# Sums and next-block similarities issued in turns, with differences and blend weights one step ahead of the blends

**Profile.** One profiled execution on the slowest core, in us unless ns is written; L12 is line 12 of the kernel. 1 busy time (PEld: TensorE's weight loads), 2 busy tenths in 40 slices (PEclk: granted clock), 3 DMA queues, 4 the chain that ended last, 5 costly groups with the idle time before them and its releaser, 6 DMA issues.

```text
span 3811.0 us, 95152 instructions
## 1 busy us (share of the span) xinstructions
PE 3768.6 (99%) x26742; PEld 3431.7 (90%) x26742; DVE 3636.3 (95%) x9299; ACT 3134.6 (82%) x8259; POOL 2235.2 (59%) x2539
## 2 busy tenths in 40 slices
PE   9899999999999999999999999999999999999988
PEld 9899999999999999999999999999999999999966
DVE  7899999999999999999999999999999999999987
ACT  5688888888888888888888888888888888888888
POOL 0465666656666565666656666566665656656554
PEclk9999999999999999999999999999999999999999
DMA  5566766667666666666667666676666666666654
GB/s 152 158 217 207 222 216 218 218 211 222 215 216 215 214 220 216 217 218 215 219 206 226 215 216 218 210 223 217 218 218 211 221 215 216 215 214 221 215 168 164
DMA packets 376728, 803.24 MB, mean 211 GB/s; under 512 B 49200, under 2 KB 49792, under 8 KB 376704
## 3 DMA queue, kind: packets, MB, share of 16 engines
q1 hardware_dynamic: 279168, 537.28, 46.1%
q0 software_dynamic: 97536, 265.68, 20.3%
HBM read 533.02 MB, written 269.75 MB: 211 GB/s over the span
## 4 chain that ended last, share of the span: by engine, by line
PE 91%; ACT 2%; DVE 2%; issue 1%; DMA 0%; DVEq 0%; POOL 0%; ACTq 0%; POOLq 0%
PE conv_ps L668 23%; PE sim_bank L633 22%; PE conv_ps L673 12%; PE yt_ps L621 11%; PE xt_ps L651 11%; PE sum_bank L564 6%; PE sum_bank L566 6%; ACT square L406 1%; DVE blend L531 1%; ACT y_hi L389 1%; DVE found L513 0%; DMA blend<-centre_table,rows 0%; ACT alpha L411 0%; DVE top L509 0%; ACT result L381 0%
## 5 line engine op out<-in xcount | busy, mean ns | idle before, releaser
L351 POOL DMA_INDIRECT blend<-centre_table,rows x1923 | 1882.2, 979 | 551.8 <-issue 529.0
L633 PE MATMUL sim_bank<-class_t,stage 128*128 128x80 f32 x7792 | 934.1, 273 | 0.9 <-DVE class_t L457 0.5
L633 PEld LDWEIGHTS sim_bank<-class_t,stage 128*128 128x128 f32 x7792 | 911.8, 192 | 1.9 <-issue 0.8
L531 DVE SCALAR_TENSOR_TENSOR blend<-blend,alpha,image 128x256 f32<-128x256 f32 x2048 | 856.8, 476 | 17.6 <-ACT alpha L411 17.6
L668 PE MATMUL conv_ps<-y_hi,w_hi 128*128 128x512 f32 x2048 | 858.4, 419 | 9.1 <-ACT y_hi L389 9.1
L406 ACT ACTIVATE square<-blend 128x256 bf16<-128x256 f32 x2048 | 831.1, 427 | 14.8 <-DVE blend L487 13.6
L381 ACT ACTIVATE result<-conv_ps,bias 128x512 f32<-128x512 f32 x1024 | 648.6, 685 | 231.6 <-PE conv_ps L673 231.5
L668 PE MATMUL conv_ps<-y_hi,w_lo 128*128 128x512 f32 x2048 | 810.1, 396 | 0.0
L423 ACT ACTIVATE image<-xt_ps 128x1024 f32 (+1 forms) x495 | 508.1, 1026 | 339.6 <-PE xt_ps L651 338.1
L497 DVE TENSOR_TENSOR y_lo<-yt_ps,y_hi 128x512 fp32r<-128x512 f32 x1024 | 658.8, 685 | 12.7 <-ACT y_hi L389 12.6
L472 DVE TENSOR_TENSOR x_lo<-xt_ps,x_hi 128x1024 fp32r<-128x1024 f32 x495 | 606.0, 1224 | 35.0 <-ACT x_hi L427 14.2
(11 more groups left out here) (81 smaller groups left out, 4031.7 us busy)
## 6 DMA issues: line engine op xcount, KB each, us to landing
out_dram<-result SPq DMA_DIRECT2D x512, 512.0 KB
stage<-in_x_dram SPq DMA_DIRECT2D x496, 512.0 KB, 4.7
blend<-centre_table,rows POOLq DMA_INDIRECT x1923, 3.6
blend<-in_x_dram SPq DMA_DIRECT2D x16, 512.0 KB, 3.7
blend<-centre_table,index POOLq DMA_INDIRECT x93, 2.8
centre_table<-centre POOLq DMA_DIRECT2D x16, 80.0 KB, 2.0
blend<-in_L_conv_fc_w_dram SPq DMA_DIRECT2D x1, 256.0 KB, 4.2
blend<-in_L_conv_centroids_dram SPq DMA_DIRECT2D x1, 80.0 KB, 2.0
```

Of the source, the lines that this page charges most:

```text
L351: pool.indirect_dma_start(blend[:, u, t, :], None, table, bass.IndirectOffsetOnAxis(place[:, t:t + 1], 0)).then_inc(s_gather[u], 16)
L531: last = nc.vector.scalar_tensor_tensor(blend[:, slot, t], blend[:, slot, t], alpha[:, u % 2, t:t + 1], place[:, t], ALU.mult, ALU.add)
L633: last = nc.tensor.matmul(sim_of(b, j, u)[:, t, :], stage_of(b, u)[:, k, t * P:(t + 1) * P], class_t[:, k, :], start=(k == 0), stop=(k == ...
```

**Timings so far.**

| | before |
|---|---|
| median of 3 runs | 3809.45 us (3808.92 to 3809.93) |
| profiled execution | 3812.82 us, span 3811.0 us |
| granted TensorE clock | 0.998 of full speed |
| TensorE matmul busy | 3768.6 us, 99% |
| TensorE weight load busy | 3431.7 us, 90% |
| VectorE busy | 3636.3 us, 95% |
| ScalarE busy | 3134.6 us, 82% |
| GpSimd busy | 2235.2 us, 59% |
| chain that ended last | PE 91%, ACT 2%, DVE 2%, issue 1% |

**Reference program.**

```python
sim = einsum('bchw,nc->bnhw', normalize(features), normalize(centroids))
idx = argmax(sim, axis=1)                       # nearest of 80 classes for each pixel
mask = one_hot(idx, 80)
sum_x = einsum('bnhw,bchw->bnc', mask, features)
cent = sum_x / max(count, 1)                    # mean of each class, for each image
delta = einsum('bnhw,bnc->bchw', mask, cent) - features
alpha = exp(-mean(delta ** 2, axis=1))
x = features + alpha * delta
out = relu(einsum('bchw,oc->bohw', x, fc_w) + fc_b)
```

**Change tried.** On TensorE a step now runs: the transposes of the blended block, the transposes of block i, then the sums of block i-1 in turns with the similarities of block i+1 (one sum product, one similarity product), then the convolution. The similarities are thus taken one step ahead of their block, and the input block has to be loaded by then. The mask has two places. On VectorE a step now runs: x_lo, mask, blends, y_lo, the maximum of block i+1, the differences, the search for the index of block i+1. Before, it was x_lo, differences, y_lo, maximum, search, mask, blends. The differences and the weights alpha of a block are taken in the step before its blend (lag 33 blocks, and not 34), with ScalarE's squares and exponential at the end of its step. At the first step of an image the counts are taken between the second and the third of the four blends. Stores are issued ahead of a later load in the queue's program order. The first and the last steps keep orders of their own.

```diff
--- before.py
+++ after.py
@@ -32,6 +32,7 @@
+    DELTA = BLOCKS + 1
...
@@ -59,7 +60,7 @@
-        mask = sb("mask", [P, T, N], FP32R)
+        mask = sb("mask", [P, 2, T, N], FP32R)
...
@@ -196,6 +201,15 @@
+        def taken(b, j, u):
+            return live(b, j, u, 0) and live(b, j, u, CONV + 1)
+        def takes(b, j, u):
+            last = isinstance(b, int) and b == B - 1 and isinstance(j, int) and j == GROUPS - 1 and u == U - 1
+            return live(b, j, u, 0) and live(b, j, u, CONV) and not last
...
+            def weigh(b, j, u, lag):
+                n = nth(b, j, u) - lag
+                slot = (u - lag) % U
+                act.wait_ge(s_delta, done(n))
+                halves = 2 if lag == BLEND else 1
+                for half in range(halves):
+                    part = slice(half * T // halves, (half + 1) * T // halves)
+                    for t in range(part.start, part.stop):
+                        nc.scalar.activation(square[:, t], blend[:, slot, t], ACT.Square,
+                                             accum_out=distance[:, slot % 2, t:t + 1]).then_inc(s_dist, 1)
+                    act.wait_ge(s_dist, done(n, T) - T + part.stop)
+                    if half == 0 and behind(b, j, u, lag + 2):
+                        act.wait_ge(s_y, done(n - 2))
+                    nc.scalar.activation(alpha[:, slot % 2, part], distance[:, slot % 2, part], ACT.Exp,
+                                         scale=-1.0 / C).then_inc(s_alpha, 1)
...
+                if taken(b, j, u):
+                    keep_index(b, j, u)
...
+                    if not taken(b, j, u):
+                        keep_index(b, j, u)
+                    if live(b, j, u, DELTA):
+                        weigh(b, j, u, DELTA)
...
+            def differences(b, j, u, lag, place):
+                slot = (u - lag) % U
+                group_of = (b * GROUPS + j) - RING_GROUPS + (u - lag + RING) // U
+                dve.wait_ge(s_gather[slot], landed(T * (group_of + 1) - 1))
+                dve.wait_ge(s_kept, done(nth(b, j, u) - lag))
+                nc.vector.tensor_tensor(blend[:, slot], blend[:, slot], kept(place), ALU.subtract).then_inc(s_delta, 1)
...
+            def rests(b, j, u):
+                n = nth(b, j, u) - CONV
+                if behind(b, j, u, CONV + 1):
+                    dve.wait_ge(s_conv, done(n - 1, OC))
+                for k in range(KC):
+                    dve.wait_ge(s_y_hi, done(n, KC) - KC + k + 1)
+                    nc.vector.tensor_tensor(y_lo[:, k], yt_ps[:, k], y_hi[:, k].bitcast(FP32),
+                                            ALU.subtract).then_inc(s_y_lo, 1)
+            def maximum(n, tile, copied):
+                dve.wait_ge(s_sim, done(n))
+                if copied:
+                    dve.wait_ge(s_index, done(n - 1))
+                nc.vector.reduce_max(top[:, :], tile, AX_X).then_inc(s_top, 1)
+            def search(n, tile):
+                dve.wait_ge(s_const, 5)
+                dve.wait_ge(s_top, done(n))
+                for t in range(T):
+                    last = nc.vector.max_index(found[:, t, :], top[:, t:t + 1].to_broadcast([P, 8]), tile[:, t, :])
+                last.then_inc(s_found, 1)
...
-                    if behind(b, j, u, 1):
-                        dve.wait_ge(s_sum, done(i - 1))
-                    nc.vector.tensor_tensor(mask[:, :, :], order[:, :, :], per_class(found[:, :, 0]), ALU.is_equal).then_inc(s_mask, 1)
+
+                    if behind(b, j, u, 2):
+                        dve.wait_ge(s_sum, done(i - 2))
+                    nc.vector.tensor_tensor(mask[:, u % 2], order[:, :, :], per_class(found[:, :, 0]), ALU.is_equal).then_inc(s_mask, 1)
...
+                        if t == T // 2 and closes(b, j, u):
+                            counts(b, j, u)
                         last = nc.vector.scalar_tensor_tensor(blend[:, slot, t], blend[:, slot, t], alpha[:, u % 2, t:t + 1],
                                                               place[:, t], ALU.mult, ALU.add)
                     last.then_inc(s_y, 1)
+                if live(b, j, u, CONV) and (live(b, j, u, 0) or entry(b, j, u)):
+                    rests(b, j, u)
+
+                late = isinstance(j, int) and j == 0 and u == 1
+                if takes(b, j, u):
+                    maximum(i + 1, sim_ps, True)
+                    if late:
+                        search(i + 1, sim_ps)
+                if live(b, j, u, 0) and live(b, j, u, DELTA):
+                    differences(b, j, u, DELTA, delta_place(b, j, u))
+                if takes(b, j, u) and not late:
+                    search(i + 1, sim_ps)
...
+            def add_to_sums(u, first, t, part):
+                return nc.tensor.matmul(sum_ps if part is x_hi else sum_ps[:, 0:C], mask[:, (u + 1) % 2, t, :], part[:, t, :],
+                                        start=(first and t == 0 and part is x_hi), stop=False, skip_group_check=True)
+            def before_sums(b, j, u):
+                i = nth(b, j, u)
+                first = isinstance(j, int) and j == 0 and u == 1
+                if first and behind(b, j, u, BLOCKS):
+                    pe.wait_ge(s_centre, b)
+                pe.wait_ge(s_mask, done(i - 1))
+                pe.wait_ge(s_lo, done(i - 1))
+                return first
...
+            def similarity(tile, place, t, k):
+                return nc.tensor.matmul(tile[:, t, :], place[:, k, t * P:(t + 1) * P], class_t[:, k, :],
+                                        start=(k == 0), stop=(k == KC - 1))
...
-                if live(b, j, u, 0):
+                if live(b, j, u, 0) and not taken(b, j, u):
...
-                if not alone(b, j, u) and not closes(b, j, u):
-                    sums(b, j, u)
...
-                if alone(b, j, u):
+                turned = takes(b, j, u) and not closes(b, j, u)
+                if not turned and not (closes(b, j, u) and not alone(b, j, u)):
                     sums(b, j, u)
+                if takes(b, j, u):
+                    if turned:
+                        first = before_sums(b, j, u)
+                    pe.wait_ge(s_load[(u + 1) % U], landed(b * GROUPS + j + (u + 1) // U))
+                    pe.wait_ge(s_found, done(i))
+                    for t in range(T):
+                        for k, part in enumerate((x_hi, x_lo)):
+                            if turned:
+                                added = add_to_sums(u, first, t, part)
+                                if t == T - 1 and k == KC - 1:
+                                    added.then_inc(s_sum, 1)
+                            last = similarity(sim_ps, stage_of(b, (u + 1) % U), t, k)
+                    last.then_inc(s_sim, 1)
```

More of the change, by code:

```diff
@@ L163, in live, with schedule @@
             return b < B or lag >= BLOCKS
-        def schedule(eng, step, end_in_full=False):
+        def schedule(eng, step, end_in_full=False, apart=1, last_apart=False):
             def group(b, j):
@@ L170, in group, with image_steps @@
                     step(b, j, u)
-            def image_steps(b):
-                group(b, 0)
-                with eng.Fori(1, GROUPS) as j:
+            def image_steps(b, end=GROUPS):
+                for j in range(apart):
+                    group(b, j)
+                with eng.Fori(apart, end) as j:
                     group(b, j)
@@ L178, in schedule @@
             image_steps(1)
-            with eng.Fori(2, B) as b:
+            with eng.Fori(2, B - 1 if last_apart else B) as b:
                 image_steps(b)
+            if last_apart:
+                image_steps(B - 1, GROUPS - 1)
+                group(B - 1, GROUPS - 1)
             if end_in_full:
@@ L238, in sim_of, with entry, pairs @@
             return sim_ps
+        def entry(b, j, u):
+            return tail(b, j, u) and isinstance(j, int) and j == 0 and u == 0
+        def pairs(b, j, u):
+            return tail(b, j, u) and live(b, j, u, BLEND) and not entry(b, j, u)
         def alpha_done(b, j, u, half):
             n = nth(b, j, u) - BLEND
-            return 2 * n - (TOTAL - BLEND) + half + 1 if tail(b, j, u) else done(n)
+            return 2 * n - (TOTAL - DELTA) + half + 1 if pairs(b, j, u) else done(n)
         def before(b, j, u):
@@ L258, in blend_place, with delta_place @@
             return ring_group(b, j) * U + u + 2 if u < 2 else ring_group(b, j, 1) * U + u - 2
+        def delta_place(b, j, u):
+            return ring_group(b, j, 1) * U + u - 1 if u else ring_group(b, j) * U + U - 1
         def rows_place(b, j, u):
@@ L266, in _, with store @@
             sp.dma_start(cent_in, centroids).then_inc(s_cent, 16)
+            def store(b2, j2, u2):
+                sp.wait_ge(s_result, done(nth(b2, j2, u2), OC))
+                sp.dma_start(out_v[b2, :, :, bass.ds((j2 * U + u2) * PIX, PIX)], result[:, u2 % 2]
+                             ).then_inc(s_store[u2 % 2], 16)
             def step(b, j, u):
                 i = nth(b, j, u)
```

(129 more changed lines are left out.)

**After the run.** New time over old: 1.0348, so slower.

| | before | after |
|---|---|---|
| median | 3809.69 us (3808.92 to 3811.39, 4 runs) | 3942.58 us (3940.95 to 3944.09, 4 runs) |
| ratio | | 1.0348, 95% interval 1.033 to 1.0366 |
| span of the profiled execution | 3811.0 us | 3941.5 us |
| granted TensorE clock | 0.998 | 0.989 |

A forecast was written before the change was run, and what follows sets the result against it. TensorE was taken to bound the steady step at 7.23 us before the change, VectorE at about 7.04 after it: 0.19 us in about 496 steps, 3809 - 94 = 3715 us, other terms about cancelling; range 3660 to 3790.

The forecast's parts named there:

- turns save TensorE time: TensorE's sums and similarities alternating: about 0.05 us saved in each of eight turns, 0.4 us a step, TensorE needing 6.85 us.
- VectorE holds the step at 7.04 us: Steady step: with TensorE needing less, VectorE's work bounds it at about 7.04 us, from 7.23; 94 us saved in about 496 steps.
- the first gathers, wanted a step earlier: Start of an image: estimated seventh of a step lost in 15 images, 15 us, about returned by filled drains and rarer late back-transposes.
- The rival named in the forecast: Ring alpha, result, y_hi, y_lo, maximum, differences, alpha closes above 7.23 us, say 7.4; about 3890 us; slower given chance 0.11.

**Why the prediction was wrong.**

The forecast was 3715 us, 2.5% faster; the kernel took 3942.58, 3.5% slower.

- **Main cause.** On VectorE the differences were put between the maximum and the search of the next block's similarities, and so behind a wait for TensorE. With the differences alone moved ahead of the maximum, and nothing else of the change undone, the kernel took 3752.65 us: 190 us less than with the change, and 1.5% less than before it. From that one place came both the lost gain of the step (7.23 us fell to 7.01) and the load waits (steps of 7.94 us fell to 7.02). The rest of the loss is the change of image, whose four steps still took 32.78 us there, against 29.72 before the change.
- **That turns save TensorE time: right, too large in size.** I estimated 0.4 us a step from weight loads that hide behind a sum's stream, and 6.85 us for TensorE's step (7.23 less 0.4 is 6.83; nothing hung on it). Eight sums and sixteen similarity passes took 2.69 us one after the other and 2.42 in turns, 0.27 us less, and TensorE's own step came to 7.0 us. The Trainium skill ("TensorE: Matmul & The Clock Gate", section "Step-by-step: what each phase is for") says that TensorE loads the next weights while the current product runs; the trace agrees, by these 0.27 us.
- **That VectorE holds the step at 7.04 us: the step that failed.** I added up each engine's own work and did not follow the new order around. The transposes of a block now come early in TensorE's step and need x_lo; x_lo comes behind search, differences and maximum; the maximum needs the similarities, and these come behind the transposes. That ring is 7.23 us long. TensorE gave its saving back by waiting about 0.22 us for x_lo (transposes of 1.09 us in place of 0.87), and the undisturbed step fell from 7.26 to 7.23 only. With the 1.2 us of differences out of the ring it fell to 7.01, TensorE's own work, so VectorE's own work did not hold it at 7.04 either.
- **The loads were left out of the sum.** The similarities, now a step ahead, need the input block a step earlier, with still two buffers. At loop turns ScalarE's result comes late: it starts 0.6 us after an alpha that the differences have made late already, and 0.1 us after it within the loop; the store waits for the result, and the load waits behind the store. At six loop turns of an image one step took 7.94 us on average, 4.0 us more in an image than before the change, about 60 us in fifteen. With the load put ahead of the store these steps took 7.23 us and the kernel 3894.28. The loads were then issued 1.2 us earlier and landed 1.5 us faster; which of the two TensorE had waited for stays open.
- **The change of image was foreseen, at a fifth of its size.** I put an estimated 1 us on the first gathers, wanted a step earlier. The four steps around the change of image went from 29.72 to 35.23 us, 5.5 us more, 83 us in fifteen. With gathers that read the input centroids and waited for no table of class means they took 29.67 us, and the kernel 3838.82. Part of the cost is TensorE's clock: at the change of image looked at, VectorE waited 3.91 us for the gathers, TensorE idled for 4.21 us, and then the mean granted clock was 0.63 over 4.2 us, a stretch partly at 1.2 and partly at 2.4 GHz. The Trainium skill ("TensorE: Matmul & The Clock Gate", section "What's actually happening") says that the clock falls to half when TensorE has been idle; the trace agrees, with 1.00 ahead of the stall, 0.63 behind it and 1.00 again from 2094 us on. Counted from start to start, over 14 changes of image, the transposes behind the stall took 1.42 us on average (0.85 in the step ahead) and the sums and similarities 3.72 (2.46). From these numbers I estimate about 1.8 of the 5.5 us for the clock; the rest is waiting.
- **The rival named in the forecast** was a ring of alpha, result, y_hi, y_lo, maximum and differences, closing at 7.4 us, with 3890 us in all. The direction and the differences were right. The ring that set the undisturbed step ran through x_lo and the transposes, and the branch through alpha and result reached TensorE by way of store and load. Moving the differences shortens both rings; that the one through x_lo set the step is read from the waits of the changed kernel. The transposes' weight loads waited for x_lo 462 times, nearly once in each step; VectorE waited for alpha 78 times and for y_hi 129 times.

The steps from the change to the time, per image: 5.5 us at the change of image, 4.0 at loop turns, 0.4 gained in the other 22 steps, 9.1 in all; fifteen images make 136 us, and 133 were measured.

**What to carry to other kernels.**

When work of several engines is reordered, the sum of each engine's durations is only a lower bound: follow each new order once around through the waits, and see which long operation stands between a wait for another engine and the result that this engine waits for. An operation that needs neither belongs ahead of the wait, as the 1.2 us of differences here (3942.58 us behind it, 3752.65 ahead of it). Work moved a step earlier also moves the time at which its inputs are wanted: look up the slack of each load and gather, with what stands ahead of it in its queue.

**What the runs showed of the hardware.**

Sums of 256 columns (258 for x_hi) in turns with similarity passes of 80 columns took 2.42 us where the same products in two runs took 2.69. TensorE's stall at a change of image was followed by a lowered clock at 13 of 14 changes (0.50 to 0.74 over 4.2 us); without the wait for the table the clock of the whole run was 0.998, against 0.989. The table's write, 80 KB, took a median of 4.0 us where a store and a load had been issued 1.3 and 0.7 us ahead of it, and 2.0 in the kernel before, where they had been issued 3.3 and 2.7 us ahead; that this spacing is the reason was not tested. The load of an input block, 512 KB, landed after 6.1 us at the loop turns of the changed kernel, and after 4.6 where it was issued ahead of the store. Between the starts of two consecutive operations of ScalarE, alpha and result, 0.6 us passed at a turn of its loop, and 0.1 to 0.15 within the loop's body.
